# Two-layer attention and expert kernel: where the context is turned, and which PSUM bank holds the output projection

## What was changed

The context of a pair (its weighed, normalised outputs) is turned to channels in quarter 1, right behind the maximum's transpose, and not in quarter 2; the turned maximum lies in columns 256 and up of X, beside it. ScalarE copies the turned maximum, then the high part of the context, then the weighed outputs, all in quarter 1. The output projection is written to the first two quarters of bank PO under the name `y_psum`, and the next weighing waits for the bias addition to have read it. The weighed outputs are turned to tokens in X at the end of the step that weighed them, and not in the first quarter of the next; VectorE normalises them there too, and does the last maximum before the bias addition.

```diff
--- before.py
+++ after.py
@@ -178,6 +178,7 @@
         PO = ps("PO", [P, H // HB, P], F32)
         X = ps("X", [P, T], F32)
         R = [ps(f"R{j}", [P, T], F32) for j in range(2)]
+        y_psum = PO[:, 0:KC, :].rearrange("p c t -> p (c t)")
 
         w_loaded = [sem(f"w_loaded{u}") for u in range(U)]
         b_loaded = sem("b_loaded")
@@ -398,6 +399,8 @@
                     wait(pe, o_un_done, ub(1, i))
                     wait(pe, fill_freed, fl(m, 8 + b // 2))
                     wait(pe, exp_done, ub(4, i, 4))
+
+                    wait(pe, y_bias_done, ub(1, i - 1))
                     for h in range(H):
                         j, q = h // HB, h % HB
                         last = pe.matmul(PO[32 * q:32 * q + 32, j, :], v_aug[:, k, b, h, :], probs[:, i % 2, h, :], start=True, stop=True)
@@ -407,8 +410,6 @@
 
                     d = i - 2
                     wait(pe, o_tok_done, ub(1, d + 1))
-                    if ub_valid(i + 1):
-                        wait(pe, mT_done, ub(1, i + 2))
                     for c in range(KC):
                         last = pe.transpose(X[:, c * P:(c + 1) * P], o_tok[:, 8 * c:8 * c + 8, :].rearrange("p h d -> p (h d)"), ident[:, :])
                     last.then_inc(oT_ready, 1)
@@ -421,17 +422,6 @@
                             scores(i + 2, j)
                         if ub_valid(i):
                             scores_turned(i, j)
-                        if j == 2 and ub_valid(d) and r not in (1, 2):
-                            turn_normalised(i)
-                        if j == 0 and ub_valid(d):
-                            wait(pe, o_un_done, ub(1, d + 1))
-
-                            if ub_valid(i):
-                                wait(pe, mT_done, ub(1, i + 1))
-                            wait(pe, y_bias_done, ub(1, d))
-                            for q in range(H // HB):
-                                last = pe.transpose(X[:, q * P:(q + 1) * P], o_un[:, q, :], ident[:, :])
-                            last.then_inc(o_turned, 1)
                         if j == 1 and ub_valid(i - 1):
                             weigh(i - 1)
                         if j == 1 and ub_valid(i + 1):
@@ -439,9 +429,8 @@
                             wait(pe, mpart_done, ub(4, i + 2))
                             wait(pe, mT_done, ub(1, i + 1))
                             wait_apart(pe, o_tok_done, ub(1, d + 1), pe_passed)
-                            pe.transpose(X[:, 0:P // 2].bitcast(BF16), mparts[:, (i + 1) % 2, :], identb[:, :]).then_inc(mT_ready, 1)
-                        if j == 2 and ub_valid(d) and r in (1, 2):
-
+                            pe.transpose(X[:, D:D + P // 2].bitcast(BF16), mparts[:, (i + 1) % 2, :], identb[:, :]).then_inc(mT_ready, 1)
+                        if j == 1 and ub_valid(d):
                             turn_normalised(i)
                         if r == 0:
                             if j == 0 and v_late:
@@ -455,9 +444,19 @@
                             fill(m, 8)
                         if j == 3 and ub_valid(d):
                             wait(pe, oT_lo_done, ub(1, d + 1))
+
+                            wait(pe, o_un_done, ub(1, min(i, N)))
                             u = (d // G) % U
-                            product(X[:, 0:D], [((oT_hi[:, kc, :], oT_lo[:, kc, :]), (whi[:, u, 3, kc, :], wlo[:, u, 3, kc, :]))
+                            product(y_psum, [((oT_hi[:, kc, :], oT_lo[:, kc, :]), (whi[:, u, 3, kc, :], wlo[:, u, 3, kc, :]))
                                                 for kc in range(KC)]).then_inc(y_ready, 1)
+                        if j == 3 and ub_valid(i - 1):
+                            wait(pe, o_un_done, ub(1, i))
+
+                            if ub_valid(i + 1):
+                                wait(pe, mT_done, ub(1, i + 2))
+                            for q in range(H // HB):
+                                last = pe.transpose(X[:, q * P:(q + 1) * P], o_un[:, q, :], ident[:, :])
+                            last.then_inc(o_turned, 1)
                         if r == 3 and j == 3 and not v_late:
                             fill(m, 9)
 
@@ -522,19 +521,21 @@
                                 wait(act, pv_done, ub(1, i - 1))
                             act.activation(probs[:, i % 2, HB * j:HB * j + HB, :].rearrange("p h q -> p (h q)"), ST[j % 2][:, :], ACT.Exp,
                                            scale=float(HD) ** -0.5).then_inc(exp_done, 1)
-                        if j == 2 and ub_valid(i - 1):
+                        if j == 1 and ub_valid(i + 1):
+                            wait(act, mT_ready, ub(1, i + 2))
+                            if ub_valid(i - 2):
+
+                                wait(act, oT_ready, ub(1, i - 1))
+                            wait(act, negmax_stacked[(i + 1) % 2], 16 * ((i + 1) // 2))
+                            act.activation(mT[:, (i + 1) % 2, :], X[0:PARTS * H, D:D + P // 2].bitcast(BF16), ACT.Copy).then_inc(mT_done, 1)
+                        if j == 1 and ub_valid(i - 2):
+                            wait(act, oT_ready, ub(1, i - 1))
+                            act.activation(oT_hi[:, :, :].rearrange("p c t -> p (c t)"), X[:, 0:D], ACT.Copy).then_inc(oT_hi_done, 1)
+                        if j == 1 and ub_valid(i - 1):
                             wait(act, pv_done, ub(1, i))
 
                             wait(act, o_turned, ub(1, i - 1))
                             act.activation(o_un[:, :, :].rearrange("p c t -> p (c t)"), PO[:, :, :].rearrange("p c t -> p (c t)"), ACT.Copy).then_inc(o_un_done, 1)
-                        if j == 2 and ub_valid(i - 2):
-                            wait(act, oT_ready, ub(1, i - 1))
-                            act.activation(oT_hi[:, :, :].rearrange("p c t -> p (c t)"), X[:, 0:D], ACT.Copy).then_inc(oT_hi_done, 1)
-                        if j == 1 and ub_valid(i + 1):
-                            wait(act, mT_ready, ub(1, i + 2))
-
-                            wait(act, negmax_stacked[(i + 1) % 2], 16 * ((i + 1) // 2))
-                            act.activation(mT[:, (i + 1) % 2, :], X[0:PARTS * H, 0:P // 2].bitcast(BF16), ACT.Copy).then_inc(mT_done, 1)
                         if r == 0:
 
                             if U == 1 and j < KC:
@@ -685,17 +686,10 @@
                     d = i - 2
                     u, b = (d // G) % U, d % G
                     for j in range(4):
-                        if ub_valid(i + 2) and j < 3:
+                        if ub_valid(i + 2):
                             maximum(i + 2, j)
                         if ub_valid(d):
-                            if j == 0:
-                                wait(dve, o_turned, ub(1, d + 1))
-                                xv = X[:, :].rearrange("p (h e) -> p h e", h=H)
-                                dve.reciprocal(o_rec[:, :].rearrange("p (h o) -> p h o", o=1), xv[:, :, HD:HD + 1]).then_inc(o_rec_done, 1)
-                                wait(dve, o_rec_done, ub(1, d + 1))
-                                dve.tensor_tensor(o_tok[:, :, :], xv[:, :, 0:HD], o_rec[:, :].rearrange("p (h o) -> p h o", o=1).to_broadcast([P, H, HD]),
-                                                  ALU.mult).then_inc(o_tok_done, 1)
-                            elif j == 2:
+                            if j == 2:
                                 wait(dve, oT_hi_done, ub(1, d + 1))
                                 dve.tensor_tensor(oT_lo[:, :, :].rearrange("p c t -> p (c t)"), X[:, 0:D], oT_hi[:, :, :].rearrange("p c t -> p (c t)"),
                                                   ALU.subtract).then_inc(oT_lo_done, 1)
@@ -703,7 +697,7 @@
                                 wait(dve, y_ready, ub(1, d + 1))
 
                                 wait(dve, y_done, ub(1, d))
-                                dve.tensor_tensor(y_bias[:, :], X[:, 0:D], bo[:, u, :], ALU.add).then_inc(y_bias_done, 1)
+                                dve.tensor_tensor(y_bias[:, :], y_psum, bo[:, u, :], ALU.add).then_inc(y_bias_done, 1)
                             if j == 3 and U == 2:
                                 if u == 0 and b == 0:
 
@@ -721,9 +715,15 @@
                                     wait(dve, y_done, ub(1, d - 3))
                                 out = x_res[:, b, :] if u == 0 else y_out[:, b % 2, :]
                                 dve.scalar_tensor_tensor(out, y_bias[:, :], p_use[:, b, u:u + 1], x_res[:, b, :], ALU.mult, ALU.add).then_inc(y_done, 1)
-                        if ub_valid(i + 2) and j == 3:
-
-                            maximum(i + 2, j)
+                        if j == 3 and ub_valid(i - 1):
+                            wait(dve, o_turned, ub(1, i))
+                            xv = X[:, :].rearrange("p (h e) -> p h e", h=H)
+                            dve.reciprocal(o_rec[:, :].rearrange("p (h o) -> p h o", o=1), xv[:, :, HD:HD + 1]).then_inc(o_rec_done, 1)
+
+                            wait(dve, o_rec_done, ub(1, i))
```

(3 more changed lines are left out.)

## The program it belongs to

```python
x = x + xattn0(layernorm(x), ctx, ctx)     # softmax(q k^T / 4) v, then @ Wo.T + bo
x = x + moe0(layernorm(x))                 # top 2 of 8 experts, plus a shared one
x = x + xattn1(layernorm(x), ctx, ctx)
n1 = ln(ln(x)); x = x + sum_m p_m * mha_m(n1)   # two units, self-attention
x = x + top2_experts(ln(x))
```

## Where the time went without the edit

| what | value |
|---|---|
| median of three executions | 3995.26 us |
| the profiled execution's own time | 3993.69 us |
| its span in the profile | 3991.9 us |
| TensorE busy (PE) | 3305.0 us, 83% of the span |
| VectorE busy (DVE) | 2522.3 us, 63% |
| ScalarE busy (ACT) | 1700.9 us, 43% |
| GpSimd busy (POOL) | 1556.5 us, 39% |
| mean granted TensorE clock | 0.906 of full speed |

### Its profile

The page is one execution under the profiler, slowest core; times in us unless marked ns, Lnnn a source line. Parts: engine busy times, 40 slices in busy tenths (PEclk is TensorE's granted clock), DMA queues, the critical chain, the costliest instruction groups (busy, mean ns, idle before and its releaser), DMA issues. The chain is left out here.

```text
span 3991.9 us, 98866 instructions
## 1 busy us (share of the span) xinstructions
PE 3305.0 (83%) x32004; PEld 2841.8 (71%) x32005; DVE 2522.3 (63%) x5692; ACT 1700.9 (43%) x3522; POOL 1556.5 (39%) x3040
## 2 busy tenths in 40 slices
PE   5989964599899993788885689888888883779999
PEld 4777753499799992667674477777777773779998
DVE  5777759644344443777774577777777776944444
ACT  3565540133333331555553355555555551023333
POOL 3444426165233325667652334343434334201110
PEclk8999985599999996999998799999999996579999
DMA  5666635354222225788763354555444543423332
GB/s 131 167 161 164 166 107 168 89 111 115 68 76 76 76 70 137 183 189 196 190 167 102 94 130 128 131 128 127 129 124 126 131 127 104 133 79 95 94 94 85
DMA packets 711486, 495.69 MB, mean 124 GB/s; under 512 B 85081, under 2 KB 690137, under 8 KB 711145
## 3 DMA queue, kind: packets, MB, share of 16 engines
q1 hardware_dynamic: 674969, 438.57, 41.8%
q0 software_dynamic: 36176, 52.66, 5.3%
HBM read 192.79 MB, written 93.46 MB: 72 GB/s over the span
## 5 line engine op out<-in xcount | busy, mean ns | idle before, releaser
L1567 DVE TENSOR_TENSOR experts_xT_lo<-experts_PX,experts_xT_hi 128x256 fp32r<-128x256 f32 x264 | 112.1, 425 | 479.5 <-ACT experts_xT_hi L1549 479.5
L523 ACT ACTIVATE mha_probs<-mha_ST 128x512 f32<-128x512 f32 x512 | 303.9, 594 | 255.2 <-PE mha_ST L391 253.4
L1544 ACT ACTIVATE experts_hid<-experts_PH 128x512 f32<-128x512 f32 x264 | 157.9, 598 | 560.3 <-PE experts_PH L1504 560.3
L523 ACT ACTIVATE xattn_probs<-xattn_ST 128x512 f32<-128x512 f32 x512 | 302.9, 592 | 185.5 <-PE xattn_ST L391 185.2
L681 DVE TENSOR_REDUCE xattn_nmax<-xattn_S 128x4 f32<-128x512 f32 x512 | 344.4, 679 | 12.4 <-PE xattn_S L379 12.4
L681 DVE TENSOR_REDUCE mha_nmax<-mha_S 128x4 f32<-128x512 f32 x512 | 340.0, 680 | 5.9 <-PE mha_S L379 5.8
L1528 PE MATMUL experts_PY<-experts_wd_hi,experts_hT_hi 128*128 x1056 | 318.9, 302 | 0.1
L1528 PE MATMUL experts_PY<-experts_wd_lo,experts_hT_hi 128*128 x1056 | 297.5, 282 | 0.0
L1528 PE MATMUL experts_PY<-experts_wd_hi,experts_hT_lo 128*128 x1056 | 297.0, 281 | 0.0
L379 PE MATMUL mha_S<-mha_ks,mha_qs 96*128 96x128 bf16 x2048 | 207.5, 225 | 22.6 <-DMA mha_ks<-mha_k_parts 18.1
L1504 PE MATMUL experts_PH<-experts_wu_hi,experts_xT_hi 128*128 x528 | 211.6, 401 | 5.1 <-DVE experts_xT_lo L1567 5.1
(11 more groups left out here) (300 smaller groups left out, 10411.0 us busy)
## 6 DMA issues: line engine op xcount, KB each, us to landing
xattn_qs<-xattn_q_parts SPq DMA_DIRECT2D x384, 128.0 KB, 2.6
xattn_ks<-xattn_k_parts SPq DMA_DIRECT2D x384, 128.0 KB, 2.5
mha_qs<-mha_q_parts SPq DMA_DIRECT2D x384, 128.0 KB, 2.5
mha_ks<-mha_k_parts SPq DMA_DIRECT2D x384, 128.0 KB, 2.5
expert_rows_scratch<-experts_y_out SPq DMA_DIRECT2D x136, 128.0 KB, 1.9
xattn_ctx_in<-in_ctx SPq DMA_DIRECT2D x32, 512.0 KB, 5.3
x_scratch<-xattn_y_out SPq DMA_DIRECT2D x128, 128.0 KB, 2.6
route_x_in<-x_scratch SPq DMA_DIRECT2D x32, 512.0 KB, 4.6
```

The costliest lines, as they stand in the source:

```text
L523: act.activation(probs[:, i % 2, HB * j:HB * j + HB, :].rearrange("p h q -> p (h q)"), ST[j % 2][:, :], ACT.Exp, scale=float(HD) ** -0.5). ...
L1544: act.activation(hid[:, i % 2, :], PH[i % 2][:, :], ACT.Gelu).then_inc(gelu_done, 1)
L1567: dve.tensor_tensor(xT_lo[:, k, :, :].rearrange("p c t -> p (c t)"), PX[k][:, 0:D], xT_hi[:, k, :, :].rearrange("p c t -> p (c t)"), ALU.s ...
```

## Measured

Change in run time: -2.3%.

The changed kernel takes 3901.55 us (median of four runs, 3894.37 to 3906.11) against 3992.34 us before: a ratio of 0.9769, 95% interval 0.9749 to 0.9789, or 91 us less. The profiled execution had a span of 3904.4 us.

The account below looks back on a forecast made before the run. The prediction took TensorE to set the pace in the attention phases, losing most at two waits on bank X. Its terms, 84 + 48 - 40 = about 90 us less, gave 3905 us, between 3850 and 3975.

Parts of the forecast that it names:

- TensorE sets the pace, and waits 132 + 48 us on one bank: Attention phases: TensorE is the pacing engine, losing 132.3 us before the output projection and 48.1 us at the bias addition.
- 84 us of the waits for the low part go: Before the output projection: the chain to the low part starts 1.2 us earlier, so 84 us of TensorE's waits go.
- 0.4 us of each wait stays: At the low part: VectorE does the third maximum first, itself 0.4 us later, so 121 x 0.4 = 48 us stay.
- The 48 us at the bias addition go too: At the bias addition: TensorE's 48 us of waits go, since the projection no longer sits in X.
- 40 us come back as new waits: New waits: 20 us before the maximum's transpose, 20 us more in the second cross-attention, where other work binds.
- The way to slower: VectorE's row binds, 256 steps lose 0.5 us each while the 90 us still go: near 4033 us; chance of slower 0.13.

## Afterwards

### Why the prediction came out right, and which of its terms were wrong

The total was right: 3905 us forecast, 3901.55 us measured. That it came so close is in good part luck: the gain at the low part was put at 84 us of waits where 44 us went, the waits that come up at 40 us where some 70 us came, two gains were missing altogether, and the errors cancelled. What each part of the change is worth, as ratios to the kernel before:

| what was in the kernel | ratio (95% interval) |
|---|---|
| the projection in the weighing bank, alone | 0.992 (0.9898 to 0.9941) |
| the turn to channels ahead, with ScalarE's new order, alone | 0.9905 (0.9878 to 0.9933) |
| both | 0.9849 (0.9821 to 0.9877) |
| both, and the last maximum ahead of the bias addition | 0.9773 (0.9754 to 0.9791) |
| both, and the turn to tokens at the step's end | 0.9818 (0.9798 to 0.9837) |
| all four: the change | 0.9769 (0.9749 to 0.9789) |

**The main cause.** The 91 us come from three places at which an engine stood in its own program order. The normalised outputs are turned to channels earlier, with ScalarE's copies in the new order (38 us alone, 0.95% of 3992 us). The projection left the bank that the next turn needed (32 us alone; 60 us for the two together). And VectorE's last maximum moved into the time in which VectorE waits for the projection (30 us on top of the two, 20 us when taken back out of the whole). The turn to tokens at the step's end brings nothing beside these: 0.9773 without it, 0.9769 with it. (With the last maximum late it is 0.9849 without and 0.9818 with it, and those intervals overlap.)

**"TensorE sets the pace, and waits 132 + 48 us on one bank."** Right as to the places, but one was missing (below). The edits aimed at the one and at the other each gave time by themselves. The Trainium skill's page "Perfetto Trace Analysis", section "Matmuls", says that independent matmul groups should rotate through different PSUM banks; this case agrees, with the waits for the bias addition going from 48.1 to 0.5 us once the projection had another bank.

**"84 us of the waits for the low part go."** Mis-sized: 44 us went, from 132.3 to 87.9 us (36 us with the turn to channels alone). The step that failed is "0.4 us of each wait stays", 48 us in all: I took 1.09 us, the average of 121 waits, as if all were of one kind. The single waits in the trace are of two kinds. In the two-unit attention, 14 of the 53 waits before, 36.3 of 73.7 us, come right behind a wait of VectorE at the layer-norm statistics for the load of the next input; in the kernel after it is 14 of 50, 38.2 of 62.1 us. None of that went. The other 107 waits of the three phases, 96.1 us before, are 80 waits and 49.7 us after, nearly the 48 us that were forecast to stay of all. One place of the first kind, in the kernel after (start, duration, engine, idle time before in brackets):

```profile
2448.80 0.76 DVE L584 BATCH_NORM_STATS2 mha_stats<-mha_x_in 128x6 f32<-128x256 f32 x2 [2.06 <-DMA mha_x_in<-x_scratch]
2449.47 0.68 DVE L682 TENSOR_REDUCE mha_nmax<-mha_S 128x4 f32<-128x512 f32 x1
2450.06 0.42 DVE L694 TENSOR_TENSOR mha_oT_lo<-mha_X,mha_oT_hi 128x256 fp32r<-128x256 f32 x1
...
2450.53 0.39 PE L332 MATMUL mha_PO<-mha_whi,mha_oT_hi 128*128 128x256 f32 x1 [2.63 <-DVE mha_oT_lo L694]
```

TensorE's wait is charged to the low part, but it began with a DMA: VectorE takes the statistics, the third maximum and the low part in this order. No reordering of the turn reached such waits. That an earlier load would take them away was not tried. Of the waits of the second kind, the third maximum (0.68 us) holds most: with the low part taken ahead of it, all waits for the low part fell from 87.9 to 47.7 us, of which 36.8 us are the 14 behind the load, and the ratio fell from 0.9769 to 0.9723. ScalarE no longer holds them: VectorE's waits for its high part fell from 135.3 to 16.7 us in the whole change.

**"The 48 us at the bias addition go too."** The waits went; the time did not follow in full. With the bank alone the kernel gained 32 us (0.8%), while 12 us of new waits came up for the normalised outputs and 13 us for the maximum, beside smaller ones.

**What the prediction did not have.** It read the reordered maximum only as part of a longer row on VectorE. The row that shows its worth was VectorE's wait for the projection, 128.1 us before, with a maximum of 0.68 us behind it in each of 256 steps. With the maximum ahead, that wait is 59.6 us; put back, it is 131.2 us and 20 us of time are lost. The Trainium skill's page "PSUM — Partial Sum Buffer", section "Engine vs sequencer instructions", says that VectorE's queue is a strict FIFO; this trace agrees, since the order of two instructions alone moved the time, by these 20 us.

And it did not have a third wait on bank X, which the table of waits lists with 0.7 us only. In the kernel before, the turn of the normalised outputs waited for ScalarE to copy the turned maximum out of X; in the kernel after, the maximum lies beside them in X and they need not wait. One step of the kernel before, and one of the kernel after:

```profile
3000.20 0.27 ACT L537 ACTIVATE mha_mT<-mha_X 48x128 bf16<-48x128 bf16 x1 [0.58 <-PE mha_X L442]
3000.23 0.39 PE L391 MATMUL mha_ST<-mha_qs,mha_ks 99*128 99x128 bf16 x4
...
3000.62 0.41 PE L413 MATMUL mha_X<-ident,mha_o_tok 128*128 128x128 f32 x2
```

```profile
2954.71 0.23 PE L432 MATMUL mha_X<-identb,mha_mparts 128*128 128x128 bf16 x1
...
2954.77 0.39 PE L414 MATMUL mha_X<-ident,mha_o_tok 128*128 128x128 f32 x2
```

The wait is counted as busy time, because a score product is listed with 0.22 us although the next can start 0.055 us behind it. In the trace of the kernel before, the first of these transposes starts 0.14 us after the end of ScalarE's copy in 231 of the 256 steps. The time from the start of the matmul in front of it adds up to 56.7 us there, to 20.6 us with the turn to channels alone and to 21.0 us after: 36 us, as much as the low part's waits lost with the turn alone. How much of the turn's 38 us belongs to either was not run.

**"40 us come back as new waits."** Too small, and mostly in other places. The rows of TensorE's waits that grew in the attention phases add up to some 70 us: for the normalised input's low part (33.1 to 49.2 us in the cross-attentions, 13.7 to 18.5 us in the two-unit attention), for the cross-attentions' normalised tokens (88.8 to 102.0 us), of the scores for the maximum (7.5 to 19.4 us), for GpSimd's maximum parts (38.9 to 49.1 us), for ScalarE's copy of the weighed outputs (none to 7.4 us) and for the turned maximum's row (4.3 to 10.4 us). At the maximum's transpose, where 20 us were forecast, only 2 us came up in all (47.1 to 49.1 us), as the waits for the normalised outputs there went (8.2 us before). The second cross-attention gained 17.2 us where the first, with as many steps, gained 35.5 us, as forecast.

**The way to slower** (VectorE's row becomes the loop that binds, 256 steps lose 0.5 us each) did not come: VectorE was busy 310.62 of 400 us after, 309.85 before.

Open: whether the last maximum's new place alone, without the other parts, is worth its 20 to 30 us was not run, nor was ScalarE's order apart from the earlier transposes.

### What to carry to other kernels

Before pricing a wait of the pacing engine by its average, list its single waits and follow the long ones one engine further back: the engine that it is charged to may itself have stood at an unrelated wait, here a load at the statistics. A wait can also hide in busy time, where a matmul is listed as longer than the distance to the next; the distance from start to start shows it. In an engine that runs in order, look for a wait with ready work behind it; swapping the two cost no instruction here and was worth 20 to 30 us. And a wait taken away is worth less than its length: with the 48 us at the bias addition gone, 32 us came out, while other waits on the same loop came up.

### What the runs showed that was not expected

TensorE's busy time fell by 43.0 us with the same instructions, as much as its idle time (44.5 us). The clock did not do it: the granted clock of the three attention phases is 0.99, 0.97 and 0.96 before and 1.00, 0.95 and 0.95 after, and the listed times of all matmuls add up to more after (9134.0 us) than before (9099.5 us). They stand closer together. The starts in the trace show where: at the first transposes of the normalised and of the weighed outputs, the time from the start of the matmul in front, less the idle time that is listed, went from 53.2 and 51.1 us to 18.1 and 32.6 us. These 53.6 us are mostly waits on bank X that the table of waits does not count; over the other instructions the busy time rose by about 11 us.

ScalarE now waits for the turned outputs before it copies the turned maximum out of the bank that both share:

```profile
ACT mha_mT L530 <- PE mha_X L414: 55.6, 64, 1.2
```

This puts the maximum's row later. TensorE's waits for that row are 4.0 us after against 1.0 us before in the two-unit attention, and 6.4 against 3.3 us in the cross-attentions: 6 us that come up. What they cost in time was not run.
